# Folding the value and output weights among the normalised tiles, and the attention bias added by VectorE

### What does this kernel compute?

```python
x = x + attn(layernorm(x))
x = x + ffn(layernorm(x))

# attn, d = 1024, 2048 tokens
q = tanh(x @ W_charge.T + b_charge)[..., 0]
phi_c = mags * q[..., None] ** arange(5)
shell = x @ W_shell.T + b_shell                      # 64 wide
shell = shell / maximum(norm(shell), 1e-12)
proj = shell @ omega.T + rff_bias                    # 32 wide
phi_s = concatenate([cos(proj), sin(proj)]) * rff_scale
phi = (phi_c[..., :, None] * phi_s[..., None, :]).reshape(b, n, -1) @ W_combine.T
logits = einsum('bnd,bmd->bnm', phi, phi) * T / temp  # T = exp(-0.03 |i - j|)
attn = softmax(where(causal, logits, -inf))
V = x @ W_v.T + b_v
out = (attn @ V) @ W_out.T + b_out

# ffn, 16 experts of 512, top 2, and a shared part of 1024
y = sum over the two chosen experts e of gate_e * (silu(x @ w1[e].T + b1[e]) * (x @ w3[e].T + b3[e])) @ w2[e].T (+ b2[e])
y = y + (silu(x @ sw1.T + sb1) * (x @ sw3.T + sb3)) @ sw2.T + sb2
```

### What was edited?

- `fold` becomes two halves of 8 matmuls. The first half fold stands ahead of the norms of chunk 3, the others between the feature matmuls; `phi(2)` and `phi(3)` come after values tiles 0 and 3.
- The attention bias is computed on all 128 partitions (`bias_rows`), one half at layer-norm tile 14 and one after the last shell matmuls, and copied to SBUF. VectorE adds it to the residual rows, tiles 0 to 7 beside the values tiles 4 to 11 and tiles 8 to 15 after the attention tiles 4 to 11. The bias matmuls of the values tiles go.
- Row scores come three values tiles later, and the key scores and maxima with them.
- The transposed W_out is loaded when 8 input tiles are there, the W_v pieces in between the later ones.
- 6,656 columns of an expert are cast and 1,536 gathered as f32; one expert more is cast behind the second half of the shared weights.

```diff
-AHEAD, AHEAD_DMAS = 7168, 4
+AHEAD, AHEAD_DMAS = 6656, 4
...
-    brow0 = pPT[0:1, 0:1024]
...
+    beff_bc = hbuf[:, 7168:8192]
...
-    for key in ([("w", i) for i in range(8)] + [("b", 0)] + [("v", i) for i in range(12)]
+    for key in ([("b", 0)] + [("w", i) for i in range(8)] + [("v", i) for i in range(12)]
...
-        c, r = divmod(tt, 4)
+        c, r = divmod(tt - 3, 4)
         tiles = (r, 4 + r) if c == 0 else (8 + r,) if c == 1 else (12 + r,) if c == 2 else ()
         return [(qi, b) for qi in tiles for b in range(qi // 4 + 1)]
 
+    MAX_BESIDE = {7: 0, 8: 1, 12: 2}
+
     def keys_beside(tt):
-        c, r = divmod(tt, 4)
-        return [(c - 1, c * r + i) for i in range(c)]
+        first = [(0, tt - 7)] if 7 <= tt < 11 else []
+        second = [(1, 2 * (tt - 8) + i) for i in range(2)] if 8 <= tt < 12 else []
+        third = [(2, 3 * (tt - 12) + i) for i in range(3)] if tt >= 12 else []
+        return first + second + third
...
-            if dc == 1 and tt >= 4 and tt % 4 == 0:
-                score_turn["m", tt // 4 - 1, 0] = len(score_turn)
+            if dc == 1 and tt in MAX_BESIDE:
+                score_turn["m", MAX_BESIDE[tt], 0] = len(score_turn)
...
-        for t0, t1 in X_PIECES[:-2]:
+        for t0, t1 in X_PIECES[:5]:
             e.wait_ge(landed(f"x{t0}"), 16)
         e.dma_start(out=wo_t.rearrange("p (a b) -> p a b", b=2048),
                     in_=W["woT"].rearrange("p (a b) -> p a b", b=2048)).then_inc(landed("woT"), 16)
         for q in range(4):
+            t0, t1 = X_PIECES[5 + q]
+            if q % 2 == 0:
+                e.wait_ge(landed(f"x{t0}"), 16)
             e.dma_start(out=wv_nat[:, q * 2048:(q + 1) * 2048], in_=W["wv"][:, q * 2048:(q + 1) * 2048]
                         ).then_inc(landed(f"wv{q}"), 16)
-        for t0, t1 in X_PIECES[-2:]:
-            e.wait_ge(landed(f"x{t0}"), 16)
+        e.wait_ge(landed(f"x{X_PIECES[6][0]}"), 16)
+        e.wait_ge(landed(f"x{X_PIECES[8][0]}"), 16)
...
-        for x in range(11, 13):
+        for x in range(11, 12):
             cast_ahead(x)
         e.wait_ge(*pe.of("pv", NTT - 1))
         cast_shared(1)
-        for x in range(13, NE):
+        for x in range(12, NE):
...
+        def shell_charge(c):
+            e.wait_ge(*act.of("lnev", 1, 4 * c + 3))
+            if c == 0:
+                e.wait_ge(*dve.of("ev_sq"))
+            if c >= 2:
+                e.wait_ge(*dve.of("n2m", c - 2))
+            group((psA, psB)[c % 2][:, :], [(wsq[:, dc * 128:(dc + 1) * 128], lnT(dc, c * 512, (c + 1) * 512))
+                                            for dc in range(NDC)]).then_inc(*pe.tick("shq", c))
+
+        def norms(c):
+            e.wait_ge(*act.of("sqr", c))
+            group((psA, psB)[c % 2][0:64, :], [(ones_f[0:64, :], kbuf[c % 2][0:64, :])]).then_inc(*pe.tick("n2", c))
+
+        def bias_rows(half):
+            bank = pair("b", 0)[half]
+            if half == 0:
+                e.wait_ge(landed("woT"), 16)
+                e.wait_ge(landed("bo"), 16)
+                e.wait_ge(*dve.of("ev_small"))
+            at = half * 512
+            group(bank[:, :], [(ones1[0:1, :], bout_row[:, at:at + 512])], final=False)
+            group(bank[:, :], [(bv_col[:, m:m + 1].broadcast_to([128, 128]),
+                                wo_t[:, m * 1024 + at: m * 1024 + at + 512]) for m in range(8)],
+                  first=False).then_inc(*pe.tick("beff", half))
 
         def proj(c):
             e.wait_ge(*dve.of("shn", c))
             if c < 2:
-                e.wait_ge(*act.of("evac", 2 + c))
+                e.wait_ge(*dve.of("n2m", 2 + c))
             else:
                 e.wait_ge(*dve.of("t2", c - 2))
             group((psA, psB)[c % 2][:, :], [(w_om, shn[c])]).then_inc(*pe.tick("proj", c))
...
             group((psE_f, psG)[c % 2][0:64, :], [(w_c[0], tp(0, c)), (w_c[1], tp(1, c)), (w_c[2], tp(2, c)[0:64, :])]
                   ).then_inc(*pe.tick("phi", c))
 
-        def fold(dc):
+        def fold(dc, half):
             pc, pd = pair("w", dc)
-            if dc == 0:
-                e.wait_ge(landed("woT"), 16)
-            if dc % 2 == 0:
-                e.wait_ge(landed(f"wv{dc // 2}"), 16)
-            if dc == 1:
-                e.wait_ge(*dve.of("n2m", 3))
-            if dc >= 2:
-                e.wait_ge(*pair_freed("w", dc))
-            group2(pc[:, :], pd[:, :], [wv_nat[:, dc // 2 * 2048 + m * 256 + dc % 2 * 128: dc // 2 * 2048 + m * 256 + dc % 2 * 128 + 128]
-                    for m in range(8)],
-                   [wo_t[:, m * 1024: m * 1024 + 512] for m in range(8)],
-                   [wo_t[:, m * 1024 + 512:(m + 1) * 1024] for m in range(8)]).then_inc(*pe.tick("wvo", dc))
-
+            if half == 0:
+                if dc % 2 == 0:
+                    e.wait_ge(landed(f"wv{dc // 2}"), 16)
+                if dc == 1:
+                    e.wait_ge(*dve.of("beff1"))
+                if dc >= 2:
+                    e.wait_ge(*pair_freed("w", dc))
+            ms = range(half * 4, half * 4 + 4)
+            m = group2(pc[:, :], pd[:, :],
+                       [wv_nat[:, dc // 2 * 2048 + m * 256 + dc % 2 * 128: dc // 2 * 2048 + m * 256 + dc % 2 * 128 + 128]
+                        for m in ms],
+                       [wo_t[:, m * 1024: m * 1024 + 512] for m in ms],
+                       [wo_t[:, m * 1024 + 512:(m + 1) * 1024] for m in ms], first=half == 0, final=half == 1)
+            if half == 1:
+                m.then_inc(*pe.tick("wvo", dc))
+
+        e.wait_ge(*pool.of("idbf"))
+        for s in range(NTT):
+            if s >= 2:
+                e.wait_ge(*act.of("lnev", 1, s - 2))
+            ln_transpose(1, s)
+            if s % 4 == 1 and 5 <= s:
+                shell_charge((s - 5) // 4)
+            if s % 4 == 3 and 7 <= s:
+                norms((s - 7) // 4)
+            if s == NTT - 2:
+                bias_rows(0)
+        shell_charge(3)
+        bias_rows(1)
+        fold(0, 0)
+        norms(3)
         proj(0)
+        fold(0, 1)
         proj(1)
-        fold(0)
-        fold(1)
+        fold(1, 0)
+        fold(1, 1)
+        fold(2, 0)
+        fold(2, 1)
         proj(2)
-        fold(2)
+        fold(3, 0)
+        fold(3, 1)
+        proj(3)
+        fold(4, 0)
+        fold(4, 1)
         phi(0)
-        fold(3)
-        proj(3)
+        fold(5, 0)
+        fold(5, 1)
+        fold(6, 0)
+        fold(6, 1)
         phi(1)
-        fold(4)
-        fold(5)
-        phi(2)
-        fold(6)
-        fold(7)
-        pc, pd = pair("b", 0)
-        e.wait_ge(*pair_freed("b", 0))
-        e.wait_ge(landed("bo"), 16)
-        group2(pc[0:1, :], pd[0:1, :], [bv_col[:, m:m + 1] for m in range(8)],
-               [wo_t[:, m * 1024: m * 1024 + 512] for m in range(8)],
-               [wo_t[:, m * 1024 + 512:(m + 1) * 1024] for m in range(8)],
-               pre_c=[(ones1[0:1, 0:1], bout_row[:, 0:512])],
-               pre_d=[(ones1[0:1, 0:1], bout_row[:, 512:1024])]).then_inc(*pe.tick("beff"))
-        phi(3)
+        fold(7, 0)
+        fold(7, 1)
...
             if tt == 0:
                 e.wait_ge(*act.of("wvev1", 7))
+            if tt == 3:
...
-                e.matmul(pc[:, :], lnT(dc, tt * 128, (tt + 1) * 128), wvo(dc)[:, 0:512], start=dc == 0, stop=False)
-                e.matmul(pd[:, :], lnT(dc, tt * 128, (tt + 1) * 128), wvo(dc)[:, 512:1024], start=dc == 0, stop=False)
+                e.matmul(pc[:, :], lnT(dc, tt * 128, (tt + 1) * 128), wvo(dc)[:, 0:512],
+                         start=dc == 0, stop=dc == NDC - 1)
+                m = e.matmul(pd[:, :], lnT(dc, tt * 128, (tt + 1) * 128), wvo(dc)[:, 512:1024],
+                             start=dc == 0, stop=dc == NDC - 1)
+                if dc == NDC - 1:
+                    m.then_inc(*pe.tick("vp", tt))
                 if dc % 2 == 0 and dc // 2 < len(rows):
                     row_scores(*rows[dc // 2])
-                if dc == 1 and tt >= 4 and tt % 4 == 0:
-                    max_rows(tt // 4 - 1)
+                if dc == 1 and tt in MAX_BESIDE:
+                    max_rows(MAX_BESIDE[tt])
                 if dc % 2 == 1 and 0 <= dc // 2 - 4 + len(keys) < len(keys):
                     key_scores(*keys[dc // 2 - 4 + len(keys)])
-            if tt == 0:
-                e.wait_ge(*dve.of("beff1"))
-            e.matmul(pc[:, :], ones1[0:1, :], brow0[0:1, 0:512], start=False, stop=True)
-            e.matmul(pd[:, :], ones1[0:1, :], brow0[0:1, 512:1024], start=False, stop=True).then_inc(*pe.tick("vp", tt))
...
+            if tt == 0:
+                phi(2)
+            if tt == 3:
+                phi(3)
...
-            if s % 4 == 1 and 9 <= s:
-                c = (s - 9) // 4
+            if s % 4 == 2 and 10 <= s:
+                c = (s - 10) // 4
...
+        fold_evict(0)
         turns(0)
         turns(1)
-        fold_evict(0)
+        fold_evict(1)
         sines(0)
-        fold_evict(1)
+        fold_evict(2)
         sines(1)
```

(62 more changed lines are left out.)

### What did one profiled run look like?

One profiled execution on the slowest core, in us unless ns is written; L12 is line 12 of the kernel. 1 busy time (PEld: TensorE's weight loads), 2 busy tenths in 40 slices (PEclk: granted clock), 3 DMA queues, 4 the chain that ended last, 5 costly groups with the idle time before them and its releaser, 6 DMA issues.

```text
span 857.4 us, 12104 instructions; the slowest of 8 cores (838.3 to 857.4 us)
## 1 busy us (share of the span) xinstructions
PE 734.9 (86%) x4046; PEld 337.3 (39%) x4046; DVE 375.5 (44%) x635; ACT 250.3 (29%) x414; POOL 268.9 (31%) x304
## 2 busy tenths in 40 slices
PE   1468799999889999899888689679979998969992
PEld 0232333334445544444444245334435544433330
DVE  4765734435755467552122122212213223135877
ACT  2567423344352331111322122213213323220000
POOL 0380000000002300022555356445536665115540
PEclk9978999999999999999999999999989999898997
DMA  8999999999977999989859998993893899777997
GB/s 256 271 151 111 110 117 113 108 111 114 147 121 121 135 148 125 112 136 247 187 171 311 201 268 238 290 195 123 235 208 111 276 230 285 177 195 246 313 316 304
DMA packets 54107, 163.64 MB, mean 191 GB/s; under 512 B 19817, under 2 KB 19945, under 8 KB 49440
## 3 DMA queue, kind: packets, MB, share of 16 engines
q0 software_dynamic: 39136, 115.45, 74.7%
q1 hardware_dynamic: 10368, 33.25, 10.8%
q10 hardware_dynamic: 4544, 14.16, 4.5%
HBM read 328.50 MB, written 66.58 MB: 461 GB/s over the span
## 4 chain that ended last, share of the span: by engine, by line
PE 58%; DMA 25%; DVE 8%; issue 5%; ACT 3%; POOL 1%; SPq 0%; DVEq 0%; ACTq 0%; POOLq 0%
PE psA L542 8%; PE psB L542 7%; PE psH L542 6%; DMA fmA<-w13b,hbuf 6%; DMA fmA<-w,hbuf 6%; DMA fmA<-y_dr,hbuf 5%; PE psC L554 4%; PE psD L555 4%; PE psG L542 4%; DMA warena<-w13b,hbuf 4%; PE psD L542 3%; PE psF L692 2%; DMA biasf<-biases 2%; PE psH L693 2%; PE psE L561 2%
## 5 line engine op out<-in xcount | busy, mean ns | idle before, releaser
L1056 ACT COPY hbuf<-psF 128x512 bf16<-128x512 bf16 x47 | 27.6, 586 | 165.9 <-PE psF L561 165.9
L410 POOL DMA_DIRECT2D warena<-sw x2 | 1.1, 548 | 223.8 <-PE psE L561 223.8
L435 POOL DMA_INDIRECT warena<-w_bf,hbuf x31 | 30.7, 989 | 82.1 <-PE psB L542 32.3
L554 PE MATMUL psC<-fmA,hbuf 128*128 128x512 bf16 x124 | 47.0, 379 | 7.0 <-DMA fmA<-w,hbuf 5.6
L502 POOL DMA_INDIRECT fmA<-y_dr,hbuf x32 | 35.7, 1115 | 49.7 <-DVE xres L1490 24.5
L1043 ACT COPY hbuf<-psE 128x1024 bf16<-128x1024 bf16 x47 | 47.9, 1018 | 6.4 <-PE psE L561 6.3
L1469 DVE COPY scr<-psC 128x512 f32<-128x512 f32 x15 | 10.4, 691 | 89.5 <-PE psD L555 89.5
L1469 DVE COPY pPT<-psC 128x512 f32<-128x512 f32 x16 | 11.1, 692 | 86.7 <-PE psD L555 86.7
L561 PE MATMUL psE<-idbf,stage 128*128 128x128 bf16 x304 | 25.7, 233 | 24.9 <-DVE stage L1129 21.5
L555 PE MATMUL psD<-fmA,hbuf 128*128 128x512 bf16 x124 | 47.0, 379 | 0.0
L1469 DVE COPY hbuf<-psC 128x512 f32<-128x512 f32 x16 | 11.1, 691 | 79.0 <-PE psD L555 79.0
(11 more groups left out here) (386 smaller groups left out, 1730.3 us busy)
## 6 DMA issues: line engine op xcount, KB each, us to landing
w_bf<-w13a POOLq DMA_DIRECT2D x64, 448.0 KB, 78.8
y_dr<-hbuf SPq DMA_DIRECT2D x16, 512.0 KB, 6.9
y_dr<-pPT SPq DMA_DIRECT2D x16, 512.0 KB, 9.1
out<-xres ACTq DMA_DIRECT2D x16, 512.0 KB, 8.2
y_dr<-scr SPq DMA_DIRECT2D x15, 512.0 KB, 9.6
warena<-sw POOLq DMA_DIRECT2D x3, 2048.0 KB, 19.9
xres<-x_in SPq DMA_DIRECT2D x4, 1024.0 KB, 24.2
xres<-x_in ACTq DMA_DIRECT2D x3, 1024.0 KB, 19.6
```

The costliest lines, as they stand in the source:

```text
L435: e.indirect_dma_start(out=W13[lane][:, 0:AHEAD], out_offset=None, in_=w13_bf, in_offset=bass.IndirectOffsetOnAxis(ap=widx[:, b:b + 1], ax ...
L554: e.matmul(pc, l, rc[i], start=opens, stop=closes)
L1056: e.copy(hT[s % 2], psF_b[:, 0:512]).then_inc(*act.tick("hTev", s))
```

### How long did it take before?

| what | us |
|---|---|
| time, median of 3 runs (lowest to highest) | 865.95 (860.65 to 886.28) |
| the profiled execution | 859.03 |
| its span on the slowest core, the one shown | 857.4 |
| spans of all cores | 838.3 to 857.4 |
| PE busy in the span | 734.9 (86%) |
| DVE busy | 375.5 (44%) |
| ACT busy | 250.3 (29%) |
| POOL busy | 268.9 (31%) |
| DMA in the chain that ended last | 25% of the span |

### What happened to the run time?

Run time went down by 1.5%.

The changed kernel takes 850.54 us (median of 4 runs, 846.3 to 854.92) against 863.31 us for the kernel before on the same chip; the ratio is 0.9854, 95% interval 0.9809 to 0.9899. That is 1.5% faster, 12.6 us by the ratio. Ratios leave out the slow runs, in which some cores ran at a lower clock, and medians do not, so a ratio here is not the quotient of two medians. The profiled execution took 850.57 us; the span of its slowest core is 849.0 us (857.4 before), and over the 8 cores the mean span fell from 848.9 to 836.3 us.

A forecast was written before the change was run, and what follows sets the result against it. TensorE was taken to set the pace around the change. Routed blocks starting about 13 us earlier, less 6 for longer transfers, gave 7 to 9 us net: 866 becomes about 857 us, range 847 to 867.

The forecast's parts named there:

- The start of the values tiles: Ahead of the values tiles: bias matmuls and half folds fill TensorE's gaps, so the first values tile starts 10 to 12 us earlier.
- The slip of 3 us: Ahead of the values tiles: the feature chain was to slip some 3 us, counted within the net earlier start.
- The folds in the gaps: Normalisation stretch: bias matmuls move into its gaps and folding starts there by half folds, covering feature waits such as 4.62 us.
- The dropped bias matmuls: Values tiles: the 32 one-row bias matmuls go, at 0.23 us each, a gain of 7 us.
- the moved products: Values tiles: feature matmuls moved behind them give back 2 us.
- VectorE's eight adds: Attention tiles: eight of 16 added bias rows fall where VectorE is busy 11.7 of 13 us; charged 4 us.
- The smaller cast: Routed blocks: each expert gathers 1,536 columns as f32 instead of 1,024; longer transfers charged 5 to 8 us.
- the cast should end in time: Before the routed blocks: GpSimd waited for the cast until 381.0; with 7% fewer columns it should not hold.
- The sum: Whole kernel: routed blocks start about 13 us earlier, less 6, or 7 to 9 us net; 866 becomes about 857.

### Why was the prediction right in its result and off in its terms?

- **The main cause.** The kernel is 12.6 us faster (ratio 0.9854, interval 0.9809 to 0.9899) because the values tiles start 17.5 us earlier, at 98.0 instead of 115.5 us as the mean of the cores, and routed blocks that run 4.7 us longer (399.6 for 394.9 us) take part of it back. Of the 17.5 us, 10.0 are idle time of TensorE that is gone (from 52 us to the first values tile it was idle 12.4 us and is idle 2.4). The other 7.5 us are less busy time in that stretch: the granted clock averages 0.97 instead of 0.88, two products left it, and some layer-norm work now lies ahead of 52 us. 857 us was forecast, 850.5 measured, inside the range of 847 to 867, and a change within 2% was given 0.73.
- **The start of the values tiles was under-sized.** I had said 10 to 12 us: folds and bias in gaps, less a slip of the feature chain by 3 us. On the slowest core it was 19.7 us, on the mean of the cores 17.5. The step that failed left out what the diff does to the layer-norm loop: the clamp and scaling of the norms stand one step later in VectorE's program, and VectorE no longer idles 2.2 and 1.9 us for the norm product. With that reordering alone in the kernel before, values started 5.2 us earlier and the ratio was 0.9960. The slip of 3 us was about right (2.8), and hidden behind it: the first phases of the features began on VectorE at 71.6 us before, at 66.4 with the reordering alone and at 69.2 in the changed kernel (means of the cores).
- **The folds in the gaps.** This was forecast, and it holds: with bias and first fold put behind the norms, values started 5.2 us later and the ratio was 0.9939 instead of 0.9854, intervals apart though barely. Part of it is TensorE's clock, of which I had said nothing: there the first eight bias matmuls took 3.25 to 3.59 us on every core, and in the gaps they take 1.90. The remaining 7.1 us of the 17.5 come from the rest of the reordering, if the parts add up: two feature products moved behind values tiles (1.8 us by their rows), and waits between folds and features, of which 4.62 us for one product were gone. These were not taken apart.
- **The dropped bias matmuls brought little.** I had booked 7 us for them, less 2 us for the moved products. From the first values tile to attention tile 3 TensorE is busy 7.1 us less (84.3 for 91.4 us, mean of the cores), but idle 5.1 us more (6.5 for 1.4), in new waits for maxima, exponentials and the layer norm of 0.9 to 1.5 us each; the stage is 2.0 us shorter. The attention tiles behind it lose 1.7 us again, so that up to the issue behind attention tile 11 it took 145.3 us before and 145.0 after. VectorE's eight adds there are charged with 2.0 us (143.0 without them, in one run), where I had charged 4. Moving the row scores two tiles forward left the stretch at 145.3; what limits the values tiles stays open, and VectorE's other eight adds, which stand beside them, were not taken out.
- **The smaller cast.** I had charged 5 to 8 us for gathering 1,536 columns of an expert as f32 instead of 1,024, and 4.7 were measured. Alone in the kernel before it costs 5.9 us of routed stretch, with TensorE's waits for these columns up from 12.1 to 18.5 us. That the cast should end in time, which I had taken from the 7% fewer columns, held, and this is what the price buys: with 7,168 columns cast in the changed kernel GpSimd waited 15 us for the cast, the first output product of the routed blocks came at 419.0 instead of 409.8 us, and their whole stretch took 402.6 us instead of 399.6.
- **The sum.** It was not right as written. The terms gave 11 to 13 us for the start of the routed blocks (10 to 12, plus 7, less 2, less 4), and I went on with 13; less 5 to 8 that is 5 to 8 us, and not the 7 to 9 I wrote, of which the 857 takes the upper end.

Put together: from the start of the values tiles to the gathers I had forecast a gain of 1 us (7 less 2 less 4), and 0.1 was measured; that these are close is luck, since the missing gain and the over-charged adds nearly cancel. Against 857 us the kernel is 6.5 us faster. Of this, 2.7 us are the kernel before, which took 863.3 us beside the changed one and not the 866 I had started from. The rest is a larger gain, 12.6 us by the ratio where the 857 had 9: the values tiles start 17.5 us earlier instead of 10 to 12, and the smaller terms take some of it back.

### What carries over to other kernels?

When a diff moves work among engines that run in program order, read the idle time in front of each moved instruction on every engine, also of those that the description doesn't name: here a clamp placed one step later was worth as much as the filled gaps. A setting that only costs in one kernel can pay in the next: casting 7,168 columns ahead was right in the kernel before, and too much once the stage behind it came 17 us earlier. And instructions taken from a busy engine are only a gain if nothing else sets the pace just behind them: here 7 us of matmuls went, and waits took 5 of them.

### What did the runs show that I had not expected?

- The total of a stage with scores strewn among its matmuls hardly depended on where they stood: two tiles forward moved 6 us from its end to its beginning, sum 145.3 against 145.0 us.
- TensorE's granted clock in one and the same stretch differs from core to core: with bias and folds put behind, the last shell product took 3.45 us on core 1 and 1.89 us on the other seven.
- With 7,168 columns cast in the changed kernel, the late cast shows not at the block whose gather it held (its first matmul came at 394.4 us, against 394.1) but two blocks on, where TensorE waited 8.15 us on the slowest core. The gathers of the first two blocks were issued late there and those of the third on time; on the one core whose landings the trace has, the third block's took 17.8 and 18.8 us, against 9.9 and 10.9 on that core of the kernel before. That they had to share the transfers with the late ones is the likely reason, and was not tested.
